# New DMA times in the planner of an eight-core transformer kernel, and all orders made anew

### Which function is being tuned?

```python
def layer_stack(x):            # x: (2, 1024, 128), 4 layers, 16 heads of 8
    h = x
    for l in range(4):
        xn = _ln(h, ln1_w[l], ln1_b[l])
        q, k, v = xn @ Wq.T + bq, xn @ Wk.T + bk, xn @ Wv.T + bv
        rel = einsum('bhqd,ld->bhql', q + u, pos_emb)
        scores = (q @ k.T + _rel_shift(rel)) * 8 ** -0.5       # causal mask, softmax
        h = h + softmax(scores) @ v @ Wo.T + bo
        fn = _ln(h, ln2_w[l], ln2_b[l])
        h = h + gelu(fn @ W1.T + b1) @ W2.T + b2               # 128 -> 512 -> 128
    return h
x = x + layer_stack(_layernorm(x))
y = _layernorm(x)              # mixture: 8 experts, 2 chosen, 1 shared, 128 -> 512 -> 128
x = x + SCALE * (shared(y) + sum_e gates[e] * expert_e(y))
```

### What was edited?

In the planner's simulation a transfer stage now takes SP 540 ns for every DMA that it issues (before: 100 to 400 ns for the whole stage). Its landing is no longer a constant alone: the stages of one queue share a `ring`, in which each one's data time (by its size) is added behind that of the one before, and readers are ready no earlier than the end of it plus 1200 ns. The constants of landing become smaller. On ScalarE and VectorE a "max" or "score" stage may start the overlap (95 or 80 ns) before the end of the one before of its kind. All urgencies in `SOONER` are new, and with them the orders of all five queues and the PSUM banks. No instruction that the engines execute is added or taken out, as far as the diff shows; their order and the semaphore values that follow from it change. In the diff below most of the rows of `SOONER` are left out.

```diff
--- before.py
+++ after.py
@@ -264,23 +264,27 @@
 MOST = {"act": 4, "dve": 3}
 TO_READER, TO_ARRAY, TO_OTHER, NEW_SHAPE, NEW_TABLE = 260, 160, 70, 95, 1283
 OVERLAP = {"act": 95, "dve": 80}
-LANDING = {"first": 900, "shift": 2000, "store": 3300, "load": 4000}
+ISSUE = 540
+LANDING = {"first": 900, "shift": 1040, "store": 1500, "load": 2400}
+RING_START, RING_END = 700, 1200
+TRANSFERS = ("first", "table", "rot", "late", "wa", "wd", "we", "store", "load", "shift")
 SLACK = {"pe": 300, "act": 200, "dve": 300, "pool": 300, "sp": 300}
 
 
 
-SOONER = {("act", "a"): 5673, ("act", "copy"): 72015, ("act", "d"): 52405, ("act", "exp"): -68016,
...
-          ("pool", "mask"): 28772, ("sp", "first"): 7495, ("sp", "late"): 20873, ("sp", "load"): -29445,
-          ("sp", "out"): -10832, ("sp", "rot"): 3015, ("sp", "shift"): -8358, ("sp", "store"): -17920,
-          ("sp", "table"): 3759, ("sp", "wa"): 1024, ("sp", "wd"): 14140, ("sp", "we"): 4898}
+SOONER = {("act", "a"): -10725, ("act", "b2"): 9786, ("act", "copy"): 6244, ("act", "d"): 6549,
...
+          ("pool", "a"): -2652, ("pool", "d"): -3422, ("pool", "low"): -2194, ("pool", "mask"): 99796,
+          ("sp", "first"): -17867, ("sp", "late"): 90, ("sp", "load"): -11458, ("sp", "out"): -3100,
+          ("sp", "rot"): 6978, ("sp", "shift"): 120, ("sp", "store"): -1527, ("sp", "table"): -15632,
+          ("sp", "wa"): -8002, ("sp", "wd"): 6554, ("sp", "we"): 11999}
 
 
 class Stage:
@@ -289,7 +293,7 @@
         self.after, self.before = [x for x in after if x], []
         self.tail, self.ready, self.end = 0, 0, None
         self.banks = HALVES if name[0] in ("max", "score") else 1
-        self.at, self.held = [], []
+        self.at, self.held, self.data = [], [], 0
 
     def readers(self):
 
@@ -300,11 +304,12 @@
 
     def lag(self, other):
 
-        if self.engine == "sp":
-            return 30 if other.engine == "sp" and other.name[0] != "load" and self.name[0] != "shift" \
+        if self.name[0] in TRANSFERS:
+            return 30 if other.name[0] in TRANSFERS and other.name[0] != "load" and self.name[0] != "shift" \
                 else LANDING.get(self.name[0], 1500)
         if self.engine == other.engine:
-            return 0 if self.engine == "pe" else 30
+            in_turn = self.name[0] == other.name[0] in ("max", "score")
+            return 0 if self.engine == "pe" else -OVERLAP[self.engine] if in_turn else 30
         if self.engine == "pe":
             return TO_READER
         return TO_ARRAY if other.engine == "pe" else TO_OTHER
@@ -363,13 +368,13 @@
             add("dve", ("x_centre",), n * 310, ("dve", ("a", 0, "centre")))
         else:
             add("dve", ("x", b), n * 720 + 2000, ("sp", ("table",)), ("dve", ("x", 1) if b == 2 else ("x_centre",)))
-    for name in (("rot",), ("shift", 0), ("wd", 0), ("late",), ("wa", 1), ("wd", 1)):
-        add("sp", name, 300, ("sp", ("load", 0, 1)))
+    for name, n in ((("rot",), 1), (("wd", 0), 5), (("late",), 9), (("wa", 1), 2), (("wd", 1), 5)):
+        add("sp", name, n * ISSUE, ("sp", ("load", 0, 1)))
     for l in range(2, L):
-        add("sp", ("wa", l), 200, ("act", ("a", of_layer(l - 2)[-1], "v")))
-        add("sp", ("wd", l), 400, ("dve", ("d", steps_of(l - 2)[-1], "down")))
+        add("sp", ("wa", l), 2 * ISSUE, ("act", ("a", of_layer(l - 2)[-1], "v")))
+        add("sp", ("wd", l), 5 * ISSUE, ("dve", ("d", steps_of(l - 2)[-1], "down")))
     for e in range(EXPERTS):
-        add("sp", ("we", e), 100, ("act", ("score", e, 0, 0, 0)), ("sp", ("wd", 1)), e and ("sp", ("we", e - 1)))
+        add("sp", ("we", e), ISSUE, ("act", ("score", e, 0, 0, 0)), ("sp", ("wd", 1)), e and ("sp", ("we", e - 1)))
     for k in range(PROJECTIONS):
         a_stages(add, full, k)
     for q in range(len(QUADS)):
@@ -378,7 +383,18 @@
         d_stages(add, full, k)
     for slot in range(SLOTS):
         expert_stages(add, full, slot)
+    for (engine, name), stage in stages.items():
+        stage.data = ring_time(name)
     return stages
+
+
+def ring_time(name):
+
+    if name[0] in ("store", "load"):
+        slots = Q_SLOTS * has_queries(name[1]) * query_columns(name[1]) if name[0] == "load" or name[2] == "q" else 0
+        keys = K_SLOTS * len(block_tiles(name[1])) * P if name[0] == "load" or name[2] == "k" else 0
+        return (slots + keys) * (1.42 if name[0] == "load" else 1.1) / (1 + (name[0] == "load" and in_haste(name[1])))
+    return {"shift": 50, "we": 1500, "wd": 2500, "wa": 1000, "late": 4500, "rot": 1500}.get(name[0], 0)
 
 
 def a_stages(add, full, k):
@@ -429,14 +445,14 @@
             k and ("sp", ("store", before, "k")), k and has_queries(before) and ("sp", ("store", before, "q")))
         add(engine, ("low", k, what), 200 + (1.9 if engine == "pool" else 1.05) * columns, ("act", ("high", k, what)))
     if has_queries(k):
-        add("sp", ("store", k, "q"), 300, ("pool", ("low", k, "q")), (low_engine(k, "rel"), ("low", k, "rel")),
+        add("sp", ("store", k, "q"), (3 + in_haste(k)) * ISSUE, ("pool", ("low", k, "q")), (low_engine(k, "rel"), ("low", k, "rel")),
             k and ("sp", ("store", before, "k")))
-    add("sp", ("store", k, "k"), 200, (low_engine(k, "k"), ("low", k, "k")),
+    add("sp", ("store", k, "k"), 2 * ISSUE, (low_engine(k, "k"), ("low", k, "k")),
         ("sp", ("store", k, "q")) if has_queries(k) else ("sp", ("store", before, "k")))
     free = freed_by(k)
     for half in range(1 + in_haste(k)):
         last = ("sp", ("load", k, 0)) if half else k and ("sp", ("load", before, int(in_haste(before))))
-        add("sp", ("load", k, half), 400, ("sp", ("store", k, "k")), has_queries(k) and ("sp", ("store", k, "q")), last,
+        add("sp", ("load", k, half), HALVES * (1 + has_queries(k)) * 450, ("sp", ("store", k, "k")), has_queries(k) and ("sp", ("store", k, "q")), last,
             free is not None and ("pe", last_score(free)))
 
 
@@ -456,9 +472,9 @@
     add("pe", ("top", q), 220, ("dve", ("max", q, len(items) - 1)), bank="dve", shape="columns")
     add("dve", ("top", q), 580, q and ("dve", ("top", q - 1)), q >= 2 and ("sp", ("shift", q - 2)))
     if q:
-        add("sp", ("shift", q), 150, ("dve", ("top", q)), ("sp", ("shift", q - 1)))
+        add("sp", ("shift", q), 2 * ISSUE, ("dve", ("top", q)), ("sp", ("shift", q - 1)))
     else:
-        add("sp", ("shift", q), 150, ("dve", ("top", q)), ("sp", ("load", 0, 1)))
+        add("sp", ("shift", q), 2 * ISSUE, ("dve", ("top", q)), ("sp", ("load", 0, 1)))
     for u in range(n_units(k)):
         w, columns = UNIT_NO[k, s, u], span(k, u)[1]
         for i, heads in enumerate(unit_groups(k, u)):
@@ -580,6 +596,7 @@
     fills = {"act": [], "dve": []}
     turn = {reader: 0 for reader in fills}
     holder = [None] * BANKS
+    ring = dict.fromkeys(orders, 0)
 
     def start(stage):
 
@@ -641,9 +658,13 @@
             for half, b in enumerate(stage.at):
                 stage.held = [*stage.held, holder[b]]
                 holder[b] = fills[stage.bank][half - stage.banks if stage.name[0] == "max" else -1]
+        if stage.data:
+            ring[engine] = max(ring[engine], at + RING_START) + stage.data
         for other in stage.before:
             left[other] -= 1
             other.ready = max(other.ready, stage.end + stage.lag(other))
+            if stage.data and stage.lag(other) > 30:
+                other.ready = max(other.ready, ring[engine] + RING_END)
             if not left[other]:
                 waiting[other.engine].append(other)
     filling = [x for x in every if x.bank]
```

More of the change, by code:

```diff
@@ L266 @@
 OVERLAP = {"act": 95, "dve": 80}
-LANDING = {"first": 900, "shift": 2000, "store": 3300, "load": 4000}
+ISSUE = 540
+LANDING = {"first": 900, "shift": 1040, "store": 1500, "load": 2400}
+RING_START, RING_END = 700, 1200
+TRANSFERS = ("first", "table", "rot", "late", "wa", "wd", "we", "store", "load", "shift")
 SLACK = {"pe": 300, "act": 200, "dve": 300, "pool": 300, "sp": 300}
-SOONER = {("act", "a"): 5673, ("act", "copy"): 72015, ("act", "d"): 52405, ("act", "exp"): -68016,
[L273 to L276, removed]
[4 rows of a table removed]
-          ("pool", "mask"): 28772, ("sp", "first"): 7495, ("sp", "late"): 20873, ("sp", "load"): -29445,
-          ("sp", "out"): -10832, ("sp", "rot"): 3015, ("sp", "shift"): -8358, ("sp", "store"): -17920,
-          ("sp", "table"): 3759, ("sp", "wa"): 1024, ("sp", "wd"): 14140, ("sp", "we"): 4898}
+SOONER = {("act", "a"): -10725, ("act", "b2"): 9786, ("act", "copy"): 6244, ("act", "d"): 6549,
+          ("act", "exp"): 7127, ("act", "gates"): -12877, ("act", "gelu"): -36409, ("act", "high"): -3680,
+          ("act", "score"): 2559, ("act", "up"): 19092, ("act", "x2"): -5114, ("dve", "a"): 931,
+          ("dve", "choose"): 1758, ("dve", "context"): 6288, ("dve", "d"): 5740, ("dve", "down"): -69,
+          ("dve", "input"): -5348, ("dve", "logits"): -16721, ("dve", "low"): -270, ("dve", "max"): -6099,
```

(2 more changed lines are left out.)

### Where does the old version spend its time?

How to read it: one execution, slowest core, us unless ns; L and a number is a source line. 1 busy time by engine, 2 the same in 40 slices (tenths; PEclk the granted TensorE clock), 3 DMA queues, 4 the chain that set the end, 5 groups by cost and what they waited for, 6 DMA issues and landing times.

```text
span 607.3 us, 15361 instructions; the slowest of 8 cores (598.1 to 607.3 us)
## 1 busy us (share of the span) xinstructions
PE 502.3 (83%) x5812; PEld 266.8 (44%) x5812; DVE 448.3 (74%) x1194; ACT 387.7 (64%) x573; POOL 184.3 (30%) x429
## 2 busy tenths in 40 slices
PE   3065989988799798698979969979999757899977
PEld 2042433444354354253434434434534444445967
DVE  8577799889679769759968867869596367794341
ACT  2124467766777677567776757747888734578873
POOL 0223333335323525505333243606036320020000
PEclk9767889999989989899989979979999975999998
DMA  7695022010600410400440031130100131000000
GB/s 178 149 267 147 3 67 83 3 36 28 165 3 20 114 43 24 134 1 2 130 99 4 27 107 49 50 84 2 37 2 2 36 98 44 27 3 3 1 6 5
DMA packets 33086, 34.68 MB, mean 57 GB/s; under 512 B 8125, under 2 KB 27366, under 8 KB 32598
## 3 DMA queue, kind: packets, MB, share of 16 engines
q1 hardware_dynamic: 33014, 33.71, 21.0%
HBM read 23.20 MB, written 10.29 MB: 55 GB/s over the span
## 4 chain that ended last, share of the span: by engine, by line
PE 48%; DVE 13%; ACT 11%; DMA 10%; issue 8%; POOL 5%; SPq 4%; ACTq 0%; DVEq 0%; POOLq 0%
PE bank_pv L1455 13%; PE banks L1400 7%; ACT probs L1428 7%; PE banks L1312 6%; DVE top L1344 4%; PE banks L1219 4%; PE banks L1214 4%; DMA k_scratch<-split_k 2%; PE banks L1591 2%; PE banks L1597 2%; DMA q_stack<-neg_top 2%; DMA k_second<-k_scratch 2%; DMA k_third<-k_scratch 2%; PE banks L1077 2%; DMA k_first<-k_scratch 1%
## 5 line engine op out<-in xcount | busy, mean ns | idle before, releaser
L1344 DVE TENSOR_REDUCE top<-banks 128x1 f32<-128x512 f32 (+2 forms) x496 | 284.6, 629 | 65.8 <-PE banks L1319 37.9
L1428 ACT ACTIVATE probs<-banks 128x1024 f32<-128x1024 f32 (+2 forms) x288 | 244.6, 883 | 113.5 <-PE banks L1400 98.1
L1455 PE MATMUL bank_pv<-probs,values 128*18 128x256 f32 (+2 forms) x2304 | 157.6, 364 | 2.5 <-POOL probs L1434 2.0
L1434 POOL TENSOR_SCALAR_AFFINE_SELECT probs<-probs 128x512 f32<-128x512 f32 x96 | 60.7, 637 | 213.6 <-ACT probs L1428 213.4
L1312 PE MATMUL banks<-k_first,q_stack 56*128 56x512 f16 (+3 forms) x416 | 75.3, 381 | 35.5 <-DMA k_first<-k_scratch 17.1
L1400 PE MATMUL banks<-q_stack,k_first 58*128 58x256 f16 (+3 forms) x704 | 73.6, 287 | 20.6 <-DMA q_stack<-neg_top 10.0
L1455 PEld LDWEIGHTS bank_pv<-probs,values 128*18 128x18 f32 x2304 | 49.1, 99 | 51.9 <-issue 31.1
L1312 PEld LDWEIGHTS banks<-k_first,q_stack 56*128 56x128 f16 x416 | 19.9, 98 | 85.6 <-issue 36.4
L1400 PEld LDWEIGHTS banks<-q_stack,k_first 58*128 58x128 f16 x704 | 26.3, 98 | 59.6 <-ACT probs L1428 22.0
L1319 PE MATMUL banks<-ident,mask_b 64*128 64x64 bf16 (+1 forms) x576 | 37.5, 210 | 0.0
L1319 PEld LDWEIGHTS banks<-ident,mask_b 64*128 64x128 bf16 x576 | 28.7, 103 | 7.7 <-issue 1.7
(11 more groups left out here) (158 smaller groups left out, 684.9 us busy)
## 6 DMA issues: line engine op xcount, KB each, us to landing
we<-in_we SPq DMA_DIRECT2D x9, 512.0 KB, 4.5
q_scratch<-split_q SPq DMA_DIRECT2D x11, 256.0 KB, 2.8
q_stack<-q_scratch SPq DMA_DIRECT2D x12, 224.0 KB
k_scratch<-split_k SPq DMA_DIRECT2D x8, 256.0 KB, 3.7
w<-in_wd SPq DMA_DIRECT2D x8, 256.0 KB, 4.8
k_scratch<-split_k SPq DMA_DIRECT2D x16, 128.0 KB, 2.0
q_stack<-q_scratch SPq DMA_DIRECT2D x4, 448.0 KB
k_first<-k_scratch SPq DMA_DIRECT2D x6, 256.0 KB
```

Source lines behind the costliest of these rows:

```text
L1344: nc.vector.reduce_max(dst[:, half * HM + heads[0]:half * HM + heads[0] + len(heads), qt], bank_of("max", q, i)[:, 0:len(heads) * n].rearr ...
L1428: nc.scalar.activation(dst, src, ACT.Exp, scale=exp_scale).then_inc(act_took, 1)
L1434: nc.gpsimd.affine_select(out=tile, in_=tile, compare_op=ALU.is_ge, fill=0.0, base=0, pattern=[[0, G], [1, P]], channel_multiplier=-1).the ...
L1455: last = nc.tensor.matmul(bank_pv[r % len(bank_pv)][32 * g:32 * g + 2 * V_COLS, first + lo:first + hi], values[:, par, x, s // 2 * G + g, ...
```

### How long did it take before?

| | before |
|---|---|
| time, median of 3 runs | 604.98 us (603.65 to 608.91) |
| profiled execution: its own time | 609.28 us |
| profiled execution: span of the slowest core | 607.3 us (cores 598.1 to 607.3) |
| mean granted TensorE clock of the cores | 0.912 to 0.929 |
| busy: PE / DVE / ACT / POOL | 502.3 / 448.3 / 387.7 / 184.3 us |
| DMA traffic of a core | 34.68 MB, 57 GB/s over the span |

### Faster or slower?

New time over old: 0.9615, so faster.

| | before | after |
|---|---|---|
| time, median | 606.80 us (603.65 to 608.91, 4 runs) | 583.74 us (582.07 to 592.40, 4 runs) |
| ratio, 95% interval | 1 | 0.9615 (0.9548 to 0.9681) |
| profiled execution: its own time, span | 609.28 us, 607.3 us | 583.50 us, 581.6 us |
| TensorE busy, idle | 502.3, 105.0 us | 493.5, 88.1 us |
| mean granted clock of the slowest core | 0.912 | 0.931 |

Idle is the span less the busy time. The granted clock is the share of TensorE's full clock that the chip granted; over stretches in which it does not change, the traces have it at 1.00 (2.4 GHz) or 0.50 (1.2 GHz). The longest of the four runs after had one die at a mean granted clock of 0.89 to 0.90, and runs disturbed in this way are left out of all ratios here. The change made the kernel 3.85% faster.

A forecast was written before the change was run, and what follows sets the result against it. The prediction took TensorE to bound the kernel, busy 502.3 of 607.3 us. Its terms gave 604.98 - 2 (start) - 11 (layers) + 4 (new waits) = 596 us, with a range of 584 to 609 us.

The forecast's parts named there:

- gains at TensorE's waits for transfers: Whole kernel: same work in another order, so the gain is sought in TensorE's 40.8 us of waits for transfers.
- the start would give only 2 us: First block's serial path of projecting, storing and loading: of its longest wait, 14.3 us, only 2 us counted as recoverable.
- the size of what is hidden in the layers: Layers: of the other 26.5 us of waits for transfers, a little under half, 11 us, taken as hidden.
- The charge of 4 us: Waits for VectorE and ScalarE: short ones may grow under the new order, so 4 us was added to the time.
- only the 105 us in which TensorE is not busy could change: Whole kernel, slowest core: TensorE busy 502.3 of 607.3 us; the diff can change only the other 105 us.
- the forecast of 9 us: Whole kernel: 2 and 11 us saved, 4 us charged, taking 604.98 us to 596 us.

### Why the kernel became faster, and where the prediction was off

The main cause of the measured 3.85% is that the new order hides the stores of the split queries and keys to DRAM and their loads back, which the order before ran into. It was shown by making these transfers thin: from the fifth of the projected blocks on they move 8 columns of each piece, with the same number of transfers and the same waits on semaphores. In the order before this took off 23.6 us, from 610.55 to 586.94 us. In the changed order it took off little or nothing: the ratio to the kernel before was 0.9555 (0.9490 to 0.9619) with thin transfers and 0.9615 (0.9548 to 0.9681) with full ones. With thin transfers the new order is only 4.4 us ahead of the old one. What hides them is distance: in the two middle layers the first matmul that reads the keys of a later block begins 14.7 to 24.0 us after the issue of their load, where it was 9.0 to 9.6 us.

Which of the planner's corrections is needed is less clear. With the old gap between stages of one kind on VectorE and ScalarE put back, the kernel took 599.2 us (ratio 0.9853). With the old times of transfers put back it took 598.7 us (0.9848). With all new times and the old urgencies it took 599.4 us (0.9826). By these ratios each keeps less than half of the gain. Without the right times of transfers TensorE waits for them for 37.7 us; behind the first 100 us all of it, 19.0 us, is for the small transfer of the row maxima, and in the four longest of these waits SP had issued it right behind a load. With them, but with the old gap or the old urgencies, it waits for transfers for 4 to 6 us only, and the largest single part of what is lost is waits for ScalarE, 25 us where the changed kernel has 17.7. So the changed order came from new times of both sorts and urgencies that fit them. That right times of transfers alone could not bring the whole gain is not shown, as no urgencies were searched for them alone. A fresh search of the urgencies for the old planner made the kernel 1.1% slower (616.0 us), so the search alone is not the cause in the one case tried.

Point by point:

- That the change adds no work and gains at TensorE's waits for transfers was right: 40.8 us of them before, 2.6 us after.
- That the start would give only 2 us was near, with the other sign. The 14.3 us wait for the first keys went away, but a wait of 12.9 us for the normalization of the second block came in its place, and TensorE's waits before its first work on normalized rows grew from 8.8 to 11.3 us. TensorE is idle for 39.2 us of the first 100 us, where it was 36.9.
- The first step that failed is the size of what is hidden in the layers. "A little under half" of 26.5 us of waits for transfers, 11 us, was taken as hidden, with no row that bore on the share. Of the 26.5 us, 6.2 us lay in the first 100 us and 20.3 us behind them; the new order hid 18.8 of these 20.3 us.
- The charge of 4 us for new waits for VectorE and ScalarE was too high. Behind the first 100 us the waits for all other engines were 39.7 us before and 40.3 us after. They did grow in the first 100 us, from 15.6 to 37.4 us, as those for transfers fell there from 20.5 to 1.1 us.
- The second step that failed is that only the 105 us in which TensorE is not busy could change; its busy time was taken as fixed, and waits were counted at their own length only. The same 5812 matmuls were busy for 502.3 us before and 493.5 us after, 8.8 us less, at a mean granted clock of 0.931 in place of 0.912. With thin transfers in the order before they were busy for 492.8 us, so the busy time comes back with the waits. The idle time fell by 16.9 us; together that is the 25.7 us between the two spans, 607.3 and 581.6 us.

In one sum: 2.3 us more idle time at the start, 18.8 us less of waits for transfers behind it, 0.6 us more of other waits and 8.8 us less of busy time are 24.7 of the 25.7 us; the rest is idle time in pieces too short to be listed. The range, 584 to 609 us, missed the measured 583.7 us by 0.3 us; the forecast of 9 us was under half of the 23 us.

How the clock answers to such a wait is seen in the kernel before: the load of `k_third` ends a wait of 3.31 us at 401.59 us, and the next two stretches of 5 us have a granted clock of 0.59 and 0.73.

```profile
395.00:400.00 5.00, 3.23 (x43) 1.37 (x40) 4.62 (x9) 3.56 (x5) 1.27 (x2) 1.00 0.61 154
400.00:405.00 5.00, 3.41 (x20) 1.26 (x20) 2.30 (x5) 1.02 (x1) 0.00 (x0) 0.59 0.35 100
405.00:410.00 5.00, 5.00 (x66) 3.20 (x66) 2.86 (x6) 2.44 (x3) 0.00 (x0) 0.73 0.00 2
```

Between 100 and 450 us the kernel before has six waits for transfers of 2.74 to 3.75 us, and around the end of each or right behind it lies a stretch of 5 us with a granted clock of 0.50 to 0.66. The changed kernel has no wait there above 1.3 us, and the clock falls twice instead of six times, to 0.50 in 240 to 245 us and in 335 to 340 us. In the 5 us before these two stretches TensorE was busy for 2.97 and 3.04 us, with several short waits; so a long wait is not the only thing that the clock falls after.

A pair of matmuls of 512 columns takes 0.39 us at the full clock, 2.4 GHz, and 0.61 us right behind that wait, where the lower one, 1.2 GHz, is granted (lines of TensorE's timeline in the kernel before: start, duration, instruction):

```profile
303.78 0.39 PE L1312 MATMUL banks<-k_first,q_stack 56*128 56x512 f16 x2
...
401.59 0.61 PE L1312 MATMUL banks<-k_first,q_stack 56*128 56x512 f16 x2 [3.31 <-DMA k_third<-k_scratch]
```

The Trainium skill, "TensorE: Matmul & The Clock Gate", section "HAM oscillation — how this bites in real kernels", says that waits for transfers between groups of matmuls send the array back to half its rate, so that the next group starts slowly. By that rule such a wait for a load costs more than its length. The trace agrees, with 0.59 behind the wait of 3.31 us.

### What carries over to other kernels?

Where a planner or any cost model chooses the order, put the orders of two measured kernels to it and see whether it ranks them as the chip does: the old planner had them the wrong way round (583.1 and 611.4 us for 606.8 and 583.7 measured), the new one did not. Correct all large errors of such a model and search anew before judging one of them: here the kernel gained 1.5% with either of the two corrections taken out again, 1.7% with both and the old urgencies, and 3.85% with both and urgencies searched for them. And when a wait of TensorE for a load is counted, take the busy time that comes back with the clock as a term of its own.

### What did the runs show of the hardware?

- A granted clock of 1.00 fell to 0.59 behind a wait of 3.31 us, and to 0.54 in the 5 us around the end of one of 2.99 us at 166.37 us; in both cases it was back at 1.00 within 15 us. Over the whole kernel TensorE's busy time fell by 8.8 us at equal instructions, with the mean granted clock up from 0.912 to 0.931; that is half as much as the 16.9 us of idle time that were saved.
- A load can be much longer than the wait for it: the load of `k_first` that took 8.86 us in the chain of the kernel before, to its landing at 315.4 us, cost TensorE 2.78 us of waiting, as it had other work for the rest.
- A small transfer issued right behind a large load makes TensorE wait too: with the old times of transfers put back, the transfer of the maxima was issued at 99.10 us, 0.9 us after a load of keys, and TensorE went on only at 103.56 us, after a wait of 5.95 us.
- The Trainium skill, "DMA: Bandwidth & Descriptors", section "Rules for kernel authors", advises to issue a transfer early, compute, and wait late. The trace agrees: the same 34.68 MB move in both kernels, the loads of keys in the middle layers are issued 14.7 to 24.0 us ahead of the first matmul that reads them instead of 9.0 to 9.6, and TensorE waits 2.6 us for transfers instead of 40.8.
- Which of the planner's terms for transfers matters, the time of issue on SP or the data time in the ring, was not run by itself. The changed planner gives 606.3 us for the order before with small issue times and 580.4 us without the ring, against 608.5 us; that the data time is the larger part agrees with the 23.6 us that thin transfers gave, but the numbers are computed.
